# A GNN and mixture-of-experts kernel: gathered rows are handed to TensorE in groups of 8 instead of 4

### What is the reference?

```python
def _L0_gnn_ref(x, weight, gamma, beta, edge_weight, edge_src, edge_dst):
    N = x.shape[0]                                   # 6250 rows of 256, f32
    support = x @ hamilton                           # hamilton: 256x256, built from weight
    msgs = edge_weight[:, None] * support[edge_src]  # 100000 edges, sorted by edge_dst
    out = jax.ops.segment_sum(msgs, edge_dst, num_segments=N)
    mean = jnp.mean(out, axis=0)
    var = jnp.var(out, axis=0)
    out = (out - mean) * jax.lax.rsqrt(var + BN_EPS) * gamma + beta
    return jnp.tanh(out)
...
x = x + _L0_gnn_ref(_layernorm(x), ..., edge_weight, src, dst)
x = x + _L0_ffn_ref(_layernorm(x)[None], ...)[0]     # attention over 131072 more edges chooses among 4 experts
```

### What does the change do?

The size of a group, RG, goes from 4 to 8, for all 782 steps. With it the number of groups in the ring, RB, and so of the semaphores for landings, goes from 8 to 4, and the ring stays at 32 places. TensorE waits before every eighth step for eight gathers (before the last group for six), and GpSimd waits before every eighth gather until step k - 24 is through, instead of before every fourth until step k - 28 is.

```diff
-    RG, RS, OS = 4, 32, 14
+    RG, RS, OS = 8, 32, 14
     RB = RS // RG
```

### Where does the old version spend its time?

One profiled execution on the slowest core, in us unless ns is written; L12 is line 12 of the kernel. 1 busy time (PEld: TensorE's weight loads), 2 busy tenths in 40 slices (PEclk: granted clock), 3 DMA queues, 4 the chain that ended last, 5 costly groups with the idle time before them and its releaser, 6 DMA issues.

```text
span 2346.3 us, 32367 instructions
## 1 busy us (share of the span) xinstructions
PE 1866.9 (80%) x8909; PEld 1556.5 (66%) x8909; DVE 1024.2 (44%) x3567; ACT 1024.3 (44%) x3265; POOL 1641.7 (70%) x1684
## 2 busy tenths in 40 slices
PE   1578888897988878777999999999999898950044
PEld 0578778787888777767767777777776676630044
DVE  8656665555565655565600331322231313123175
ACT  4656666766576665303352333333333223220043
POOL 2777777777777777773777777777777777776430
PEclk7555555655555555555589999999999899975577
DMA  8933333333333333344322222221221212221657
GB/s 252 248 102 102 102 102 105 102 103 98 103 102 103 102 102 102 102 120 145 92 47 45 59 51 42 59 59 35 59 59 34 59 34 50 44 44 23 239 202 280
DMA packets 144917, 229.50 MB, mean 98 GB/s; under 512 B 42314, under 2 KB 101465, under 8 KB 144644
## 3 DMA queue, kind: packets, MB, share of 16 engines
q0 software_dynamic: 65856, 112.98, 20.8%
q1 hardware_dynamic: 78916, 114.93, 14.1%
HBM read 166.83 MB, written 60.96 MB: 97 GB/s over the span
## 4 chain that ended last, share of the span: by engine, by line
POOL 49%; PE 20%; issue 17%; DMA 6%; DVE 5%; ACT 2%; DVEq 0%; POOLq 0%; SPq 0%; ACTq 0%
POOL grow L669 27%; POOL regC L643 22%; PE bank L1590 6%; DMA regC<-x_d,regE 4%; PE bank L1637 3%; PE bank L1647 2%; PE bank L1533 2%; PE bank L1621 1%; PE bank L1613 1%; PE bank L1604 1%; ACT regA L698 1%; PE bank L1686 1%; POOL grow L683 1%; PE bank L1648 1%; DMA regB<-x_d 1%
## 5 line engine op out<-in xcount | busy, mean ns | idle before, releaser
L643 POOL DMA_INDIRECT regC<-x_d,regE x782 | 777.0, 994 | 285.6 <-issue 219.7
L669 POOL DMA_INDIRECT grow<-node_d,srt x784 | 751.9, 959 | 238.9 <-issue 238.6
L1590 PE MATMUL bank<-regC 128*128 128x64 f32 x3128 | 687.5, 401 | 200.6 <-DMA regC<-x_d,regE 183.0
L1590 PEld LDWEIGHTS bank<-regC 128*128 128x128 f32 x3128 | 648.0, 309 | 234.7 <-DMA regC<-x_d,regE 208.3
L715 ACT ACTIVATE ol<-iof,sint 128x128 bf16<-128x128 f32 x1024 | 399.4, 390 | 56.8 <-PE bank L1501 44.1
L1637 PE MATMUL bank<-regB,regC 128*128 (+2 forms) x1600 | 385.4, 393 | 34.2 <-ACT ol L829 33.6
L1157 DVE TENSOR_TENSOR regB<-regB,bank 128x128 f32 x782 | 222.9, 285 | 431.0 <-PE bank L1590 425.6
L1647 PE MATMUL bank<-regC,ol 128*128 128x256 f32 x1568 | 386.5, 390 | 0.5 <-ACT ol L829 0.5
L829 ACT ACTIVATE ol<-bank,b1s 128x256 f32<-128x256 f32 (+1 forms) x400 | 176.5, 475 | 470.5 <-PE bank L1648 462.1
L1637 PEld LDWEIGHTS bank<-regB,regC 128*128 128x128 f32 x1600 | 298.7, 196 | 113.0 <-ACT ol L829 42.7
L1647 PEld LDWEIGHTS bank<-regC,ol 128*128 128x128 f32 x1568 | 293.7, 193 | 71.4 <-issue 31.9
(11 more groups left out here) (305 smaller groups left out, 1581.8 us busy)
## 6 DMA issues: line engine op xcount, KB each, us to landing
y_d<-regA SPq DMA_DIRECT2D x49, 512.0 KB, 3.4
regB<-y_d SPq DMA_DIRECT2D x27, 512.0 KB, 6.1
x_d<-regA SPq DMA_DIRECT2D x14, 896.0 KB, 4.2
grow<-node_d,srt POOLq DMA_INDIRECT x784, 2.4
regC<-x_d,regE POOLq DMA_INDIRECT x782
sums_d<-regA SPq DMA_DIRECT2D x32, 384.0 KB, 3.8
regA<-in_x_dram SPq DMA_DIRECT2D x12, 896.0 KB, 11.2
regC<-y_d SPq DMA_DIRECT2D x21, 512.0 KB, 6.0
```

Of the source, the lines that this page charges most:

```text
L643: pool.indirect_dma_start(rows[:, k % RS, :], None, x1_d, bass.IndirectOffsetOnAxis(ap=step_src[:, k:k + 1], axis=0)).then_inc(s_row[g % R ...
L669: pool.indirect_dma_start(gslot(h)[:, t, :], None, node_d, bass.IndirectOffsetOnAxis(ap=srcu[:, h * HT + t:h * HT + t + 1], axis=0)).then_ ...
L1590: ins = pe.matmul(slot(k)[:, m * WN:(m + 1) * WN], rows[:, k % RS, m * P:(m + 1) * P], onehot[:, k % OS, :], start=True, stop=True)
```

### What were the times without the change?

| | before |
|---|---|
| median of 3 runs | 2348.09 us (2347.32 to 2350.01) |
| profiled execution, its own time | 2348.09 us |
| span of the profile | 2346.3 us |
| mean granted TensorE clock | 0.726 |
| busy: PE, DVE, ACT, POOL | 80%, 44%, 44%, 70% |
| chain that ended last | POOL 49%, PE 20%, issue 17%, DMA 6%, DVE 5%, ACT 2% |
| of it, by line | L669 27%, L643 22%, L1590 6% |

### What happened to the run time?

Run time went up by 0.84%.

| | before | after |
|---|---|---|
| median | 2347.70 us (2346.63 to 2350.01, 4 runs) | 2368.44 us (2365.35 to 2370.80, 4 runs) |
| span of the profile | 2346.3 us | 2362.6 us |
| mean granted TensorE clock | 0.726 | 0.725 |
| first to last gather start of L643 | 61.1 to 1075.2 us | 61.1 to 1089.5 us |
| the gathers of L643 in all | 777.0 us | 791.4 us |

The changed kernel is slower: the ratio is 1.0084, 95% interval 1.0067 to 1.0100. The profiled execution after is one of the shorter ones; its span is 16.3 us longer, while the medians differ by 20.7 us. The traces explain the 16.3 us; the last 4 us lie in executions without a trace.

A forecast was written before the change was run, and what follows sets the result against it. The prediction took GpSimd's gathers to bound the gather stage, the only place the change acts. Unchanged gathers and a 2.5 us later stage end gave 2348.1 + 2.5 = 2350.6 us, +0.1%, between 2346.5 and 2354.5.

The forecast's parts named there:

- the gather stage is bounded by GpSimd: Gather stage, about 61 to 1082 us: GpSimd's 782 gathers at 1.298 us each outlast TensorE's steps of about 0.90 us.
- the ring would not stall: Gather stage: TensorE runs nine steps behind GpSimd plus four more, 13, far below 24, so no stall.
- counted as 98: GpSimd in the gather stage: the 98 waits it no longer makes cost nothing, as gaps are alike with and without release.
- the 1.298 us from one gather start to the next would stay: Gather stage: 782 gathers, first issued at 61.1 and last at 1075.2 us, keep their 1.298 us each.
- the end of the stage comes 2.5 us later: Stage end: after the last gather, six steps of 0.90 us run until 1083.4 instead of 1080.9 us; everything behind shifts equally.
- the strongest way to another time: Gather stage: longer bursts change about 35 us of long gathers by a fifth, giving 2343 or 2357 us; slower 0.13.

### Why the prediction of +0.1% was wrong

**The main cause.** The change made the stage of the first gathers 14.3 us longer through a conflict between VectorE and GpSimd whose price the prediction took as constant. While GpSimd gathers rows, VectorE sorts a second list between the steps, with 306 operations of 0.68 us, each the minimum or maximum of two SBUF tiles (L1061, L1063). A gather of GpSimd that starts while one of them runs, and more than about 0.13 us before its end, is held up: it ends 0.80 to 0.83 us after the sort operation, and takes up to 1.48 us instead of 0.947. The excess of the 782 gathers over 0.947 us each was 37.0 us in the stage before and 51.8 us after. With the whole sort moved behind the stage, the gathers took 743.0 us with groups of 4 and 743.1 us with groups of 8, and the kernels differed by 2.6 us instead of 20.7. That shows the cause. The Trainium skill, page "SBUF — State Buffer", section "Who interferes with whom", states the rule: "A DVE instruction with two SBUF inputs contends with a GpSimd instruction that reads SBUF". The trace agrees: the gather reads its indices from SBUF, and it took up to 1.48 us instead of 0.947 under such an operation. The same section of the Trainium skill reports a probe in which `tensor_tensor` of VectorE did not stall a DMA; in this kernel it does, 1.39 us instead of 0.95 for the gather that starts at 269.38 us in the trace of the changed kernel, and the measurement decides.

Two inputs are not the only case. The timeline of the kernel after, an operation on one SBUF tile that covers 1024 columns in 0.69 us, where a sort operation covers 512 in 0.68, and the batch statistics, also on one SBUF tile:

```profile
65.49 0.69 DVE L1039 TENSOR_SCALAR kint<-srt 128x1024 f32<-128x1024 int32 x1
65.88 1.12 POOL L643 DMA_INDIRECT regC<-x_d,regE  x1 [0.30 <-issue]
...
532.11 1.28 DVE L1146 BATCH_NORM_STATS2 stb<-regB 128x6 f32<-128x512 f32 x2
532.34 0.95 POOL L643 DMA_INDIRECT regC<-x_d,regE  x1 [0.30 <-issue]
```

The first gather ends 0.82 us after L1039, just as under a sort operation. The second is not held up, nor are the other ten that start under a pair of batch statistics in this trace: all eleven took 0.94 or 0.95 us.

**Why groups of 8 collide more.** VectorE puts a sort operation after every second step of a burst, the steps of a group that TensorE does one after another. Where TensorE is waiting for gathers, a burst starts when the last one of its group has landed, and so its first sort operation often lies at the same point of the gathers' beat of 1.25 us: for 40 of the 76 first ones in groups of 8 it starts 0.67 to 0.75 us after a gather start. With 0.68 us of its own it ends 1.35 to 1.43 us after that start, when the next gather has run for 0.10 to 0.18 us, and holds it up little. The later ones in a burst have no such tie: steps follow each other in 1.03 us by the median and anything from about 0.5 to 1.7, gathers in 1.25. This is the sum over each stage, counted in the timelines (the number of sort operations, and the excess of the gathers that start under them):

| sort operations | groups of 4 | groups of 8 |
|---|---|---|
| first of a group | 153, excess 10.9 us, 0.07 us each | 76, excess 4.9 us, 0.06 us each |
| later ones | 153, excess 24.1 us, 0.16 us each | 230, excess 45.2 us, 0.20 us each |

The bigger group turns half of the cheap ones into dear ones (76 x 0.07 + 230 x 0.16 = 42 us instead of 35), and the dear ones get dearer, from 0.16 to 0.20 us, for the rest. That it is TensorE's wait that does this, and not the ring, is shown by two runs with one half of the change each: TensorE's groups of 8 with GpSimd's old wait took 1.0085 times as long as the kernel before (1.0063 to 1.0106), GpSimd's later wait with TensorE's groups of 4 took 1.0007 times as long (0.9996 to 1.0018). That longer bursts shift the sort operations into dearer places is argued from the table and these starts; no run isolates it. When all sort operations were put one step later, with groups of 8, the excess fell only to 48.2 us (kernel 2363.52 us), where 35 had been estimated.

**Point by point.**

- That the gather stage is bounded by GpSimd was right. The stage's end moved by what its gathers took longer.
- That the ring would not stall when GpSimd waits for step k - 24 instead of k - 28 was right. GpSimd's gaps were 285.6 us before and 285.4 us after. The waits that GpSimd saves were counted as 98; they are 94, as it skips the groups that first fill the ring (188 waits before, 94 after), and 98 is TensorE's saving. Neither enters the sum.
- That the 1.298 us from one gather start to the next would stay was the step that failed: it put the effect on the gathers at nothing. It became (1089.5 - 61.1) / 781 = 1.317 us, +14.3 us in all. The 1.298 was treated as a price of GpSimd alone, when it was 0.947 us of gather, 0.30 us of issue, and a mean 0.05 us of collisions that depend on where VectorE's work falls.
- That the end of the stage comes 2.5 us later, as the last group has six steps, was nearly right in its size. From the last gather's start to the start of the last addition it took 6.2 us before and 9.2 us after, 3.0 us more, because TensorE took up the group before last only at 1085.5 us and then ran through both groups, so the last six steps also waited for the eight before them. With the sort out of the way this was all that was left: 3.1 us in the stage's end and 2.6 us between the kernels. 14.3 + 3.0 = 17.3 us, of which 16.9 arrive at the start of the second gather stage and 16.3 at the end.
- The prediction named this mechanism as the strongest way to another time: 35 us of long gathers that the burst length might make fewer or more, with 2357 us for more. It gave all times over 0.2% longer a chance of 0.13, did not say what made those gathers long, and gave the rival too small a size: the excess grew by 40% (51.8 / 37.0 = 1.40), not by a fifth. The range ended at 2354.5 us, short of the rival's own time.

The timeline of the kernel after at the end of the stage, the last gather and the run of 56 matmuls that TensorE had before it:

```profile
1085.52 12.58 PE L1590 MATMUL bank<-regC 128*128 128x64 f32 x56 [3.64 <-DMA regC<-x_d,regE]
...
1089.45 0.95 POOL L643 DMA_INDIRECT regC<-x_d,regE  x1 [0.30 <-issue]
...
1098.61 0.29 DVE L1157 TENSOR_TENSOR regB<-regB,bank 128x128 f32 x1 [0.94 <-PE bank L1590]
```

TensorE idled 3.64 us before that burst and then had 14 steps in one go, against 6 steps in 5.41 us before.

### What carries over to other kernels?

Where the bounding engine's instructions have a median of 947 ns and a mean of 994, ask what the long ones lie beside before calling the beat constant: a change that only retimes another engine can change their number. A wait that hands work over in bigger lots makes other engines run in longer bursts, and its price is not only the latency of the last lot. If GpSimd's gathers set the pace, keep VectorE's operations on two SBUF inputs away from the gathers' starts or out of that stage; here they cost 34 us of the stage with groups of 4. Moving them out must cost less than that: with the whole sort behind the stage the kernel took 279 us longer.

### What did the runs show of the hardware that was not expected?

- A gather that starts while a 0.68 us VectorE operation on two SBUF inputs runs ends 0.80 to 0.83 us after that operation, whatever its own start, if it starts more than about 0.13 us before the operation's end; the 111 that started later than that, in the traces before and after, took 0.94 to 0.96 us. One that started 0.15 us earlier than the VectorE operation is not delayed at all (0.95 us), nor in any amount that matters one that started 0.02 to 0.07 us earlier (0.94 to 0.98 us).
- An operation on one SBUF tile with 1024 columns in 0.69 us (L1039) held a gather in the same way, to 1.12 us. Batch statistics on one SBUF tile with 512 columns, two in 1.28 us (L1146), did not: eleven gathers under them took 0.94 or 0.95 us.
- VectorE's additions with one input in PSUM and one in SBUF (L1157) and its one-hot operations with one SBUF tile of 64 columns as input (L1021) did not do this in any amount that matters: with 782 of each in the stage and no sort, the mean gather was 950 ns.
- GpSimd's gap of 0.30 to 0.32 us between gathers is the same with a wait on TensorE before it (60 times before, 19 after) and without, so the 94 waits fewer gained nothing.
